# Standing the loads of z and x1, the raw sums and the scaling into the padded image one per several states in a kernel of group norms, dilation, Mamba and two convolutions

**Profile.** The page is one execution under the profiler, slowest core; times in us unless marked ns, Lnnn a source line. Parts: engine busy times, 40 slices in busy tenths (PEclk is TensorE's granted clock), DMA queues, the critical chain, the costliest instruction groups (busy, mean ns, idle before and its releaser), DMA issues. The chain is left out here.

```text
span 1801.6 us, 26119 instructions; the slowest of 8 cores (1789.3 to 1801.6 us)
## 1 busy us (share of the span) xinstructions
PE 1413.9 (78%) x8500; PEld 1028.4 (57%) x8500; DVE 1540.5 (86%) x1369; ACT 1467.0 (81%) x2811; POOL 1481.6 (82%) x902
## 2 busy tenths in 40 slices
PE   0476797878778787869796898999878999867586
PEld 0244566666566666646564666666666666656432
DVE  6377898999999999979998799999889999999411
ACT  5487899898988789978988898999989898978350
POOL 0067999999998999979997999999979999999400
PEclk9978998999999999989998899999999999999788
DMA  5433232233333333382327233433323332323501
GB/s 127 56 94 113 77 99 86 85 92 102 93 103 90 94 93 101 104 101 94 98 94 142 80 111 82 107 90 98 91 74 104 97 105 83 111 83 104 136 18 64
DMA packets 135611, 169.97 MB, mean 94 GB/s; under 512 B 48046, under 2 KB 66740, under 8 KB 135476
## 3 DMA queue, kind: packets, MB, share of 16 engines
q1 hardware_dynamic: 134452, 166.86, 34.3%
q10 hardware_dynamic: 1024, 1.44, 0.2%
HBM read 148.85 MB, written 14.68 MB: 91 GB/s over the span
## 5 line engine op out<-in xcount | busy, mean ns | idle before, releaser
L805 POOL TENSOR_TENSOR hc<-h,c_sb 128x1024 f32<-128x1024 f32 x512 | 1207.7, 2372 | 169.1 <-DVE h L1708 119.0
L1708 DVE TENSOR_TENSOR_SCAN h<-decay,carry,u_ps 128x512 f32<-128x512 f32 x896 | 1073.6, 1255 | 50.7 <-PE u_ps L1388 26.4
L1050 ACT ACTIVATE decay<-dt,a_neg 128x512 f32<-128x512 f32 x1024 | 667.6, 711 | 13.5 <-DVE h L1708 9.2
L1388 PE MATMUL y_ps<-ident,hc 128*128 128x128 f32 x4096 | 550.2, 279 | 13.3 <-POOL hc L805 13.1
L1388 PEld LDWEIGHTS y_ps<-ident,hc 128*128 128x128 f32 x4096 | 485.3, 144 | 39.5 <-POOL hc L805 18.8
L1388 PE MATMUL u_ps<-ident,u_t 128*128 128x128 f32 x2560 | 387.0, 287 | 132.5 <-DVE h L1708 101.9
L1388 PEld LDWEIGHTS u_ps<-ident,u_t 128*128 128x128 f32 x2560 | 305.5, 147 | 275.1 <-DVE h L1708 121.3
L1038 ACT ACTIVATE u_t<-dtx_t,b_t 128x256 f32<-128x256 f32 x960 | 406.7, 496 | 8.5 <-PE u_ps L1388 7.5
L1691 DVE TENSOR_TENSOR u_ps<-dtx,u_ps 128x1024 f32<-128x1024 f32 x192 | 232.2, 1209 | 37.9 <-PE u_ps L1573 36.5
L1708 DVE TENSOR_TENSOR_SCAN h<-decay,u_ps 128x512 f32<-128x512 f32 x128 | 145.9, 1196 | 19.0 <-PE u_ps L1388 9.7
L785 POOL TENSOR_TENSOR u_t<-dtx_t,b_t 128x1024 f32<-128x1024 f32 x80 | 152.8, 1909 | 0.0
(11 more groups left out here) (189 smaller groups left out, 1210.9 us busy)
## 6 DMA issues: line engine op xcount, KB each, us to landing
c_sb<-bc_dram SPq DMA_DIRECT2D x512, 256.0 KB, 3.3
x_dram<-x SPq DMA_DIRECT2D x16, 256.0 KB, 3.9
padded<-x SPq DMA_DIRECT2D x12, 256.0 KB, 8.2
x_dram<-z SPq DMA_DIRECT2D x6, 512.0 KB, 4.6
edge<-padded SPq DMA_DIRECT2D x96, 32.0 KB
x<-x_dram SPq DMA_DIRECT2D x40, 64.0 KB, 4.0
bc_dram<-cen SPq DMA_DIRECT2D x16, 128.0 KB, 3.3
z<-x_dram SPq DMA_DIRECT2D x4, 512.0 KB, 13.1
```

The source lines that it names most:

```text
L805: pool.tensor_tensor(hc[:, at % HC_RING], h[:, at % H_RING], c_sb[:, at % C_RING:at % C_RING + 1, :].broadcast_to([P, NH, T]), ALU.mult).t ...
L1050: act.activation(decay[:, index(b, c, s) % DECAY_RING, half], dt[:, c % 2, half], ACT.Exp, scale=a_neg[:, at:at + 1]).then_inc(a_made, 1)
L1388: return pe.matmul(dst, src, ident[:, :], is_transpose=True, skip_group_check=True, **flags)
L1708: dve.tensor_tensor_scan(h[:, at % H_RING, place], decay[:, at % DECAY_RING, place], u_ps[:, u_slot(at, place)], start, ALU.mult, ALU.add) ...
```

**Starting point.**

| | us |
|---|---|
| time, median of 3 (1806.52 to 1810.48) | 1807.07 |
| the profiled execution's own time | 1803.43 |
| its span (slowest of 8 cores, 1789.3 to 1801.6) | 1801.6 |
| busy: VectorE, GpSimd, ScalarE, TensorE | 1540.5, 1481.6, 1467.0, 1413.9 |
| DVE scans L1708 (896 with carry, 128 without) | 1073.6 and 145.9 |
| a load of z in the loop, 512 KB, from issue to landing (4 of them) | 13.1 |
| a load of a row of c, 256 KB, from issue to landing (512 of them) | 3.3 |

**Computes.**

```python
x = x + _L0_conv_ref(_gn(x))
x = x + _L1_conv_ref(_gn(x), ...)
...
def step(h, inputs):                       # inside _L1, over the tokens
    dt_t, x_t, B_t, C_t = inputs
    h = h * jnp.exp(dt_t[..., None] * A) + (dt_t * x_t)[..., None] * B_t[:, None, :]
    y = jnp.einsum('bds,bs->bd', h, C_t)
    return (h, y)
...
x = x + _L2_conv_ref(_gn(x), L2_conv_weight, L2_conv_bias)
x = x + _L3_conv_ref(_gn(x), L3_conv_weight, L3_conv_bias)
return x
```

**Change tried.** The places of five kinds of work are set anew. The second image's raw sums (with their squares one state later) stand at (0, 20), (0, 24), (0, 26), (0, 30), (1, 2), (1, 8), (1, 17), (1, 20). The four loads of z stand at states 19, 23, 27 and 31 of chunk 0 in place of 18 to 21. The loads of the last rows of x1 (64 KB each, two per state) stand at (2, 12) to (2, 15) in place of (0, 18) to (0, 21). The four parts of `pad` stand at states 3, 5, 8 and 11 of chunks 1 and 4, and the first edge loads at states 12 and 13 of both. ScalarE waits for all four loads of z ahead of the first `pad` of image 1's loop.

```diff
@@ -90,15 +90,15 @@
 
 DIL_SLOTS, ADD_DILATED, DILATED_OUT, STORE_ROWS = (6, 9, 11, 13, 15), ((19, 20), (23, 24)), (21, 25), 28
 PAD_PARTS = 4
-PADDED_AT = ((1, 2), (4, 5))
-EDGES_AT = ((1, 6), (4, 10))
-LOAD_Z = (0, STORE_X2 + 1)
-RAW_SUMS = [(0, s) for s in (20, 22, 26, 28, 30)] + [(1, s) for s in (17, 19, 21)]
+PADDED_AT = [[c * S + s for s in (3, 5, 8, 11)] for c in (1, 4)]
+EDGES_AT = ((1, 12), (4, 12))
+LOAD_Z = [(0, 19), (0, 23), (0, 27), (0, 31)]
+RAW_SUMS = [(0, 20), (0, 24), (0, 26), (0, 30), (1, 2), (1, 8), (1, 17), (1, 20)]
 RAW_SQUARES = [(c, s + 1) for c, s in RAW_SUMS]
 X2_SQUARE, BAND_SQUARES = RESIDUAL + 2, (22, 26)
 Z1_SQUARES = [CONV_AT[0, k][-1] + 2 for k in range(NC)]
 
-X1_LOADS = [[(c, RESIDUAL + 1 + n) for n in range(4)] for c in (6, 0)]
+X1_LOADS = [[(c, s + n) for n in range(4)] for c, s in ((6, RESIDUAL + 1), (2, 12))]
 RAW_PIECES = 8
 RAW_AT, RAW_HALO_AT = (0, 2, 4, 6, 8, 10, 12, 14), 16
 RAW_DMAS = RAW_PIECES + 2
@@ -719,8 +719,8 @@
                             load_raw_halo(sp, b + 1)
                         if s == STORE_X2 and (b or c):
                             store_x2(b, ("out", c))
-                        if b and c == LOAD_Z[0] and 0 <= s - LOAD_Z[1] < BANDS:
-                            load_z(b, s - LOAD_Z[1])
+                        if b and (c, s) in LOAD_Z:
+                            load_z(b, LOAD_Z.index((c, s)))
                         if s == STORE_C and not last_chunk:
                             store_c(b, c)
                         if s == MOVE_PARTS and not last_chunk:
@@ -1138,6 +1138,8 @@
                 first = part * rows
                 if part == 0:
                     act.wait_ge(edges_zero, 2)
+                    if n == 0 and b < B:
+                        act.wait_ge(z_in, b * BANDS * 16)
                 normed(Z0 + n, padded[:, 1 + first:1 + first + rows, 1:W + 1].rearrange("p g (w q) -> p g q w", q=R),
                        z[:, first * W:(first + rows) * W].rearrange("p (g q w) -> p g q w", g=rows, q=R)
                        ).then_inc(padded_done, 1)
@@ -1271,9 +1273,8 @@
                         if (b, c) != (B - 1, NC - 1):
                             prepare_chunk(b, c, s)
                         for n in range(2 if b else 0):
-                            part = c * S + s - PADDED_AT[n][0] * S - PADDED_AT[n][1]
-                            if 0 <= part < PAD_PARTS:
-                                pad(b, n, part)
+                            if c * S + s in PADDED_AT[n]:
+                                pad(b, n, PADDED_AT[n].index(c * S + s))
                         norm_images(b, c, s)
                         if b + 1 < B and BAND_CHUNK <= c < BAND_CHUNK + BANDS:
                             if s == DIL_SLOTS[0]:
```

**Outcome.** New time over old: 0.996, so close to no change.

The changed kernel takes 1802.31 us (median of 19 runs) against 1808.84 us of the kernel before in the same series: ratio 0.996, 95% interval 0.9946 to 0.9974, or 7.2 us less (4.7 to 9.8). A time is the median of all runs of a kernel, while a ratio leaves out, on both sides, the slow runs, in which some cores had a lower granted clock. The profiled execution took 1795.61 us; the spans of its eight cores are 1778.8 to 1793.8 us, 6.5 us less in the mean than before (1788.3 in place of 1794.8 us).

What follows compares the result with a forecast made beforehand. The state loop's rings of VectorE scans, GpSimd products and TensorE sums set the end, so VectorE idle time is mostly lost. 10.5 + 3.5 - 1.5 + 0.5 = 13 us takes 1807 to 1794, stated as 1795 us; range 1788 to 1804 us.

Steps and rivals of the forecast that it cites:

- The loads of z: Chunk 0's z loads, spread over states 19 to 31, x1 moved away: 4 of VectorE's 14.7 us idle stay, about 10.5 gained.
- The wait for z: State 3 of chunk 1: ScalarE now waits for z itself, the last load leaving only at state 31; 1.5 us lost.
- The scalings: Padded image, both convolutions: spread over states 3, 5, 8 and 11, 3.5 us gained of 10.5 us of VectorE waits.
- The raw sums: State 20, where the first sum stays: ScalarE's 10.1 us stand for raw rows remains, only catching up eases; 0.5 us gained.

**Why the prediction was right, and which of its steps were not.**

The gain comes from the loads of z: spaced over chunk 0, they took 6.5 us out of the states around them, and with the loads of x1 moved away 7.4 us; the new places of the scalings and edge loads gave 4.4 us of it back. Lengths of states below are the time from the start of the second scan of one state to that of the next ("state 10" is from (c, 9) to (c, 10)), in image 1 unless said, as the mean of the eight cores of one execution.

**The loads of z.** The prediction said: four 512 KB loads in four states in a row hold back the row of c that GpSimd needs in each state; with the loads spaced, about 10.5 of 14.7 us of VectorE's idle time come back. The mechanism was right, and it is the main cause of the measured gain. On core 3, VectorE's waits around the loads fell from 14.7 to 5.6 us; over the eight cores, states (0, 18) to (1, 0) of image 1 fell from 52.9 to 45.5 us, and spacing z alone gave 6.5 us, moving x1's loads alone 2.0 (together they overlap). The size was too large. The prediction left 4 us of the waits, and 5.6 us stayed on core 3, where the stretch fell by 8.8 us (53.2 to 44.4); and the other cores had less to win, or more: before, the eight took 49.8 to 56.5 us, after 44.4 to 47.4, so the gain was 4.1 to 11.4 us by core. The figures of one core stood for eight.

The rows of c and the loads of z are issued by one engine, and in this stretch the rows of c landed late with the loads of z issued ahead of them: on core 3 up to 15.5 us after their issue, each 0.6 to 1.6 us behind the load of z in front of it, where the changed kernel has 3.2 to 5.2 us. By the Trainium skill, DMA: Bandwidth & Descriptors, section on queues, rings and completion order, each DMA engine takes the descriptors of one ring in their order; the trace agrees, as none of these rows landed ahead of the load of z issued in front of it, with GpSimd standing 3.6 us at a time for c.

**The wait for z.** The prediction counted 1.5 us lost to ScalarE's new wait. ScalarE did wait (4.4 us on core 5) at state 3 of chunk 1, but with the last load four states earlier and the wait gone the first sixteen states of chunk 1 took 53.5 us, as against 53.3: in the changed kernel the wait costs nothing, as the loss at the third scaling stands behind it with or without the wait. It isn't harmless as such: with the scalings at their old states 2 to 5 and z as late, the same stretch took 57.1 us, and 49.4 us with z earlier. With the third scaling moved from state 8 to 10, the two cores that waited longest for z (5.7 and 5.8 us) took 5.8 and 8.0 us for state 10, the other six 4.0 to 4.2.

**The scalings.** The prediction counted 3.5 us gained of 10.5 us of waits, 7.65 at the second convolution and 2.85 at the first. This step failed, in two places. First, the 2.85 us aren't, for the most part, the scalings': they stand at the scan of state 2 of chunk 1, and in the changed kernel that scan still waits 2.1 to 2.9 us on seven of the eight cores, before the first scaling has begun (core 5):

```profile
1003.77 2.45 DVE L1709 TENSOR_TENSOR_SCAN h<-decay,carry,u_ps 128x512 f32<-128x512 f32 x2 [2.35 <-PE u_ps L1389]
...
1007.46 2.30 ACT L1055 ACTIVATE padded<-z,g_shift,g_rstd 128x1024 f32<-128x1024 f32 x1 [4.38 <-DMA z<-x_dram]
```

So at their old states 2 to 5 the scalings of chunk 1 had hardly anything to give: state 10 took 4.0 us, against 3.5 us in chunks that have no scaling. Second, the prediction named the states ahead of the Silu (the activation at state 12), but not ScalarE's copy of x at state 9, for which TensorE waits before it may project z. In the changed kernel a scaling stands at state 8 right ahead of that copy. ScalarE (core 5) starts it at 1022.40 and comes to the copy at 1027.26; the product of TensorE behind it (L1383) starts after 3.66 us of waiting (1.54 to 1.56 us on the eight cores of the kernel before, which lost nothing here), and behind that in TensorE's order come the turned (transposed) input of state 10 (L1389) and the spread of b for state 11 (L1574), for which the two scans of state 10 wait:

```profile
1022.40 2.29 ACT L1055 ACTIVATE padded<-z,g_shift,g_rstd 128x1024 f32<-128x1024 f32 x1
...
1027.26 0.68 ACT L960 ACTIVATE xz<-proj_ps,conv_bias 128x512 f32<-128x512 f32 x1
```

```profile
1027.98 2.07 PE L1383 MATMUL proj_ps<-w_z,u_ln 128*128 128x256 f32 x4 [3.66 <-ACT xz L960]
1029.85 1.91 PE L1389 MATMUL u_ps<-ident,u_t 128*128 128x128 f32 x8
1031.56 1.91 PE L1389 MATMUL y_ps<-ident,hc 128*128 128x128 f32 x8
1033.26 0.63 PE L1574 MATMUL u_ps<-b_parts,select 96*128 96x512 bf16 x1
```

```profile
1031.12 1.28 DVE L1709 TENSOR_TENSOR_SCAN h<-decay,carry,u_ps 128x512 f32<-128x512 f32 x1 [3.69 <-POOL hc L805]
```

The profile puts VectorE's wait down to GpSimd, whose last product had just ended; but by the code a scan needs only the product of four states before, and GpSimd itself then stands 5.5 us for VectorE, so it was TensorE's input that was missing. With the scalings at the old places, state 10 took 4.0 us in chunk 1 and 11.9 us in chunk 4; in the changed kernel, 8.3 and 8.8 us. The first convolution lost 4.3 us where it had lost almost nothing, and the second won 3.1. With the third scaling moved behind the copy, to state 10, both fell to 4.8 and 4.6 us, and 3.5 and 3.9 us came up at state 13, where TensorE waits for the Silu. So of two late places each meets a wait of TensorE, while four scalings in a row at states 2 to 5 met none: ScalarE had caught up before the copy. With z late, so that the same four ended shortly before the copy, state 10 took 10.5 us. So what made the second convolution's four dear before was in all likelihood their place, states 5 to 8 and up to the copy, and not that they stood in a row. Whether states 3 to 6 of chunk 4, right behind its group norm, would be as cheap was not run. The Silu also brings two loads of an activation table, of 1.28 us each (trace). The Trainium skill, ScalarE: Activation LUTs, section on what a table load costs, has about 1283 ns for the load, and the trace agrees; the drain of about 1380 ns that it adds to each doesn't stand in this trace, where the next activation starts 0.01 us after either load has ended.

**The edge loads.** The prediction left them out. They moved from state 6 to 12 of chunk 1, behind the last scaling at state 11, whose rows they read. That alone made the second half of the chunk 2.5 us longer (49.5 to 52.0 us, in a pair of kernels that differ only in it): twelve issues of 0.7 us hold SyncE for 9.7 us, and the rows of c that it issues in the same program come late: GpSimd waited 4.5 us for them in place of 1.8 (one core of the pair). At state 6 the same issues held SyncE as long and cost nothing, so the place decides; by which of the rows and copies due at states 14 to 22 it does is not shown. In chunk 4, where they moved from 10 to 12, the half took 1.4 us more in the changed kernel, and 0.6 us more in that pair; with z spaced alone, which changes nothing there, it took 0.9 us more, so little of this is clear of the spread.

**The raw sums.** The prediction said 0.5 us, as ScalarE's stand of 10 us for the raw rows stays; the 52 states in question took 1.2 us less. No run changed the raw sums alone; over all kernels measured, the five with the new places take 165.1 us there in the mean (164.4 to 166.4) and the three with the old ones 166.7 us (166.0 to 167.9).

**The sum.** -7.4 (z and x1), +3.6 and +2.5 (chunk 1), -3.1 and +1.4 (chunk 4), -1.2 (raw sums) makes -4.2 us; the profiled executions differ by 6.5 us and the timed ones by 7.2 (4.7 to 9.8). Of the other 2 to 3 us, 1.6 lie in chunks 2 and 3, where the loads of x1 now stand; but with these loads moved alone the two chunks took 192.6 us, as against 192.4 before. The rest lie in stretches that the change doesn't touch, where the mean of an execution moves by as much; whether something of the change is in them stays open. Forecast was -13 us by the terms, and 1795 us. The kernel did become faster, within the range given, but the forecast gain was 1.8 times the measured one and three times what the stretches account for, so it is in part luck that the time lies within the range. The terms were off by 3 us too much on z, and by 2 us of gain expected from the scalings and the wait together (3.5 - 1.5), which with the edges came out as 4.4 us of loss (3.6 + 2.5 - 3.1 + 1.4).

**What to carry to other kernels.**

Large loads that share the issuing engine with a small one needed every step belong one per several steps; this was worth 7 us of 53 here. When slack work is put into an in-order engine's program, don't look at even spacing but at what another engine waits for next: no piece should stand right ahead of a result that a third engine's queue stands behind. Four scalings in a row and early (state 10 at 4.0 us) were cheaper here than four spaced up to the next results (8.3 us). Everything that must follow the last piece (here the edge loads) moves with it and needs a place of its own. A new wait, if it stands ahead of work with a later and larger delay, can cost nothing: take it away in a run before counting it. And before a wait is put down to the work beside it, see whether it began before that work did.

**What the runs showed of the hardware.**

During TensorE's wait of 3.66 us for the copy at state 9 of chunk 1 its granted clock fell to 0.50 (1.2 of 2.4 GHz), and it stayed there for the 5 us behind it; where the wait was 1.54 us at the same place (the kernel with the third scaling at state 10 in place of 8), it stayed at 1.00. Both on core 5; the columns are the stretch, its length, busy us of PE, PEld, DVE, ACT and POOL, the granted clock, DMA share and GB/s. First the changed kernel, then that with the third scaling moved.

```profile
1021.00:1028.00 7.00, 3.28 (x21) 2.03 (x19) 6.42 (x6) 7.00 (x12) 7.00 (x5) 0.93 0.30 86
1028.00:1033.00 5.00, 5.00 (x19) 4.53 (x20) 1.28 (x1) 5.00 (x10) 2.96 (x3) 0.50 0.41 109
1033.00:1038.00 5.00, 5.00 (x33) 4.11 (x32) 4.06 (x4) 4.97 (x6) 1.52 (x1) 0.91 0.06 22
```

```profile
1021.00:1028.00 7.00, 6.63 (x41) 4.55 (x40) 7.00 (x7) 7.00 (x14) 6.04 (x5) 1.00 0.28 86
1030.00:1035.00 5.00, 4.08 (x30) 3.76 (x31) 4.71 (x5) 5.00 (x10) 5.00 (x4) 1.00 0.26 64
```

So the same work of TensorE, from the first product after the wait to the end of the spread of b, took 5.9 us in the changed kernel (1027.98 to 1033.89) and 3.1 us in the other (1030.92 to 1034.01): on this core the state took 8.9 us in place of 4.0, and of these 4.9 us 2.8 came with the lower clock and 2.1 with the longer wait (3.66 in place of 1.54 us). On core 3 of the changed kernel the wait was as long (3.60 us), but the clock was back at 1.00 sooner: the same work took 4.55 us (1029.65 to 1034.20) and the state 7.5 us. In the kernel with the third scaling at state 10, core 0 waited 3.43 us with the clock at 1.00 throughout and took 5.8 us for the state; core 1 waited 3.90 us, its clock fell to 0.50, and it took 8.0 us. And an edge load of only 32 KB costs SyncE 0.7 us of issue, more than a load of 512 KB of z where nothing is queued ahead of it (0.43 us on the same engine).
